# A sandwich block on eight cores: second projection in the other set of PSUM banks, layer norm by bank, last block in four pieces

**Profiler page.** The page is one execution under the profiler, slowest core; times in us unless marked ns, Lnnn a source line. Parts: engine busy times, 40 slices in busy tenths (PEclk is TensorE's granted clock), DMA queues, the critical chain, the costliest instruction groups (busy, mean ns, idle before and its releaser), DMA issues.

```text
span 1570.6 us, 31190 instructions; the slowest of 8 cores (1560.2 to 1570.6 us)
## 1 busy us (share of the span) xinstructions
PE 1410.1 (90%) x9224; PEld 808.0 (51%) x9224; DVE 1109.0 (71%) x2991; ACT 821.1 (52%) x1663; POOL 206.1 (13%) x375
## 2 busy tenths in 40 slices
PE   2678999999999999999999999757799999999994
PEld 1445656656656656656656656434344444444441
DVE  4868877778778778778778778744556665666654
ACT  3760677777767767767767777664011211112122
POOL 1000111211221221111212213211000000000000
PEclk9999999999999999999999999768899999999997
DMA  9634334534533623624615628835824243343211
GB/s 251 211 81 83 68 73 71 89 66 64 101 61 62 109 51 66 115 47 70 113 39 80 103 47 141 149 80 135 255 62 135 81 148 94 113 129 102 84 43 80
DMA packets 185459, 155.17 MB, mean 99 GB/s; under 512 B 168496, under 2 KB 168496, under 8 KB 176976
## 3 DMA queue, kind: packets, MB, share of 16 engines
q0 software_dynamic: 15984, 90.78, 25.6%
q1 hardware_dynamic: 169312, 62.40, 18.1%
HBM read 132.19 MB, written 29.36 MB: 103 GB/s over the span
## 4 chain that ended last, share of the span: by engine, by line
PE 69%; DVE 12%; issue 7%; DMA 5%; ACT 4%; SPq 1%; POOL 0%; ACTq 0%; DVEq 0%; POOLq 0%
PE P L355 31%; PE P L431 14%; PE P L445 14%; PE P L389 5%; PE P L406 5%; ACT XB L719 2%; DMA AFM<-xb 2%; DVE T L476 2%; DMA AFM<-OUTH 2%; DVE T L479 1%; DVE XB L589 1%; DVE QR L486 1%; DMA KFM<-QN 1%; ACT LNXT L689 1%; DVE QST L493 1%
## 5 line engine op out<-in xcount | busy, mean ns | idle before, releaser
L355 PE MATMUL P<-WH,LNXT 128*128 128x384 bf16 x4096 | 760.6, 327 | 47.9 <-ACT LNXT L689 27.1
L355 PEld LDWEIGHTS P<-WH,LNXT 128*128 128x128 bf16 x4096 | 395.6, 98 | 315.0 <-issue 65.5
L719 ACT ACTIVATE XB<-P 128x512 bf16<-128x512 f32 (+3 forms) x640 | 330.4, 522 | 26.2 <-PE P L389 18.7
L724 ACT ACTIVATE S4B<-XB 128x512 bf16<-128x512 bf16 (+3 forms) x375 | 217.8, 581 | 54.0 <-ACT XB L719 1.7
L431 PE MATMUL P<-LNXT,WH 128*128 128x512 bf16 x1024 | 229.7, 386 | 13.3 <-DVE QR L620 9.0
L389 PE MATMUL P<-QFM,KFM 128*128 128x512 bf16 (+3 forms) x640 | 226.6, 361 | 3.1 <-ACT XB L719 1.9
L445 PE MATMUL P<-SW,L2F 128*128 128x512 fp8e4 x1024 | 223.3, 379 | 0.0
L476 DVE TENSOR_TENSOR T<-P,CS 128x256 f32<-128x256 f32 x256 | 107.6, 420 | 114.0 <-PE P L355 113.0
L431 PEld LDWEIGHTS P<-LNXT,WH 128*128 128x128 bf16 x1024 | 101.6, 99 | 138.9 <-issue 22.5
L774 POOL TENSOR_TENSOR S4B<-S4B,TRI 128x128 bf16<-128x128 bf16 x160 | 80.4, 504 | 689.0 <-ACT S4B L724 680.5
L445 PEld LDWEIGHTS P<-SW,L2F 128*128 128x128 bf16 x1024 | 100.0, 98 | 121.0
(11 more groups left out here) (100 smaller groups left out, 1029.1 us busy)
## 6 DMA issues: line engine op xcount, KB each, us to landing
WH<-wqkv POOLq DMA_DIRECT2D x16, 1536.0 KB, 15.7
X<-xb POOLq DMA_DIRECT2D x9, 1024.0 KB, 5.4
out<-X POOLq DMA_DIRECT2D x9, 1024.0 KB, 4.6
XB<-fwt POOLq DMA_DIRECT2D x16, 512.0 KB, 8.8
LNXT<-wout POOLq DMA_DIRECT2D x16, 512.0 KB, 12.0
attn_sc<-AFM SPq DMA_DIRECT2D x15, 512.0 KB, 4.5
XB<-xb SPq DMA_DIRECT2D x7, 1024.0 KB, 7.1
out<-QR POOLq DMA_DIRECT2D x7, 1024.0 KB, 4.7
```

Of the source, the lines that this page charges most:

```text
L355: mm = t.matmul(PQ[m % 2][:, 0:384], LNXT[:, m * E + kc * 128:m * E + (kc + 1) * 128], WH[par][:, kc * 384:(kc + 1) * 384], start=(kc == 0 ...
L719: s.activation(S2B[u % 4][:, 0:nj], PS[u % 4][:, 0:nj], ACTF.Square).then_inc(s2, 1)
L724: s.activation(S4B[u % 8][:, 0:nj], S2B[u % 4][:, 0:nj], ACTF.Square).then_inc(s4, 1)
```

**Timings so far.**

- median of 3 runs: 1570.09 us (1568.87 to 1575.7)
- profiled execution: 1572.12 us; span of the slowest core 1570.6 us, of the eight 1560.2 to 1570.6
- TensorE, VectorE, ScalarE busy: 90%, 71%, 52%
- 1200 to 1500 us: TensorE, VectorE busy: 100%, 64 to 66%; granted clock 1.00
- joined stage: first matmul at 1090.6 us, last one ends at 1548.2 us
- load of the fifth block of x: lands at 36.3 us
- transposed input of the first feed-forward: issued at 1116.6 us; the slowest to land of the first three: 13.2 us
- last store (GpSimd's queue): 1 MB, issued at 1560.2 us, 4.2 us to landing

**Reference program.**

```python
# each core: x is [2048, 2048] f32; 16 heads of 128
a = layernorm(x) @ w_qkv               # q, k, v; rope on q and k, layernorm by head
s = tril((q @ k.T) ** 4)               # by head
attn = (s / s.sum(-1)) @ v
x = x + layernorm(attn @ w_out)        # "projection"
y = layernorm(x) @ (sign(weight) * alpha).T + bias    # "feed-forward"; alpha: mean |weight| by output
out = x + layernorm(y)
```

**Patch.** Projection 1 goes to the banks of the feed-forward (P1). The feed-forward's chain does bias and bn_stats bank by bank, and bn_aggr replaces the square on ScalarE. In the last block the shift of x, the last sum and the store are done in four pieces, stored through SyncE's queue. In the first stage the factors of block 0 are computed right after its statistics, not after those of block 1.

```diff
+        def proj_bank(c):
+            return P1 if c == 1 else P0
+        def pieces(c):
+            if c == MC - 1:
+                return [(MC - 1 + q, slice(q * 512, (q + 1) * 512)) for q in range(4)]
+            return [(c, slice(0, E))]
...
 # TensorE
                 if kind == "proj":
+                    bank = proj_bank(c)
                     w.wait_ge(*rows_landed(c))
-                    w.wait_ge(o1, c)
+                    if c == 1:
+                        w.wait_ge(oh, 256)
+                        w.wait_ge(alb, 2)
+                    else:
+                        w.wait_ge(o1, 1 if c == 2 else c)
...
                 else:
                     w.wait_ge(d_l2[c % 3], 16 * (c // 3 + 1))
                     w.wait_ge(alb, 2)
-                    w.wait_ge(oh, 256)
+                    w.wait_ge(o1, 2)
...
 # VectorE, first stage
-                if 1 <= k <= MC:
...
+                if 2 <= k <= MC:
+                    factors(k - 1)
                 if k < MC:
...
                     v.bn_aggr(XM[k % 2][:, 0:2], XST[:]).then_inc(xag, 1)
+                if k == 0:
+                    factors(0)
...
 # VectorE, feed-forward
                     for nb in range(4):
+                        cols = slice(nb * 512, (nb + 1) * 512)
                         w.wait_ge(pc, 4 * c + nb + 1)
                         w.wait_ge(fin, c)
...
+                        v.tensor_tensor(Y[:, cols], PC[:, cols], ALPHB[:, cols],
                                         AOT.mult).then_inc(mul, 1)
-                    w.wait_ge(mul, 4 * (c + 1))
-                    v.scalar_tensor_tensor(Y[:], Y[:], 0.0, ACC[:], AOT.add, AOT.add,
-                                           accum_out=cm[:, 0:1]).then_inc(yb, 1)
...
+                        w.wait_ge(mul, 4 * c + nb + 1)
+                        v.tensor_tensor(Y[:, cols], Y[:, cols], ACC[:, cols],
+                                        AOT.add).then_inc(yb, 1)
+                        w.wait_ge(yb, 4 * c + nb + 1)
+                        w.wait_ge(yag, c)
+                        v.bn_stats(YST[:, nb * 6:nb * 6 + 6], Y[:, cols]).then_inc(yst, 1)
+                    w.wait_ge(yst, 4 * (c + 1))
+                    v.bn_aggr(cm[:, 0:2], YST[:]).then_inc(yag, 1)
...
-                    w.wait_ge(xsh, c + 1)
-                    v.scalar_tensor_tensor(x[:], Y[:], cm[:, 3:4], x[:], AOT.mult,
-                                           AOT.add).then_inc(fin, 1)
+                    for n, cols in pieces(c):
+                        w.wait_ge(xsh, n + 1)
+                        v.scalar_tensor_tensor(x[:, cols], Y[:, cols], cm[:, 3:4], x[:, cols],
+                                               AOT.mult, AOT.add).then_inc(fin, 1)
...
 # ScalarE, feed-forward
-                    s.activation(JUNK[:], Y[:], ACTF.Square,
-                                 accum_out=cm[:, 1:2]).then_inc(ysq, 1)
...
+                    for n, cols in pieces(c):
+                        s.activation(x[:, cols], x[:, cols], ACTF.Identity,
+                                     bias=cm[:, 7:8]).then_inc(xsh, 1)
...
 # SyncE, at its end (GpSimd stores the other blocks)
+            c = MC - 1
+            for n, cols in pieces(c):
+                w.wait_ge(fin, n + 1)
+                y.dma_start(out=out_h[c * 128:(c + 1) * 128, cols], in_=X[c % 5][:, cols]
+                            ).then_inc(d_last, 16)
+            w.wait_ge(d_last, 64)
```

More of the change, by code:

```diff
@@ L197, in build_nc @@
         OST = TE(nc.sbuf_tensor("OST", [128, 24], F32))
+        YST = TE(nc.sbuf_tensor("YST", [128, 24], F32))
         BM = [TE(nc.sbuf_tensor(f"BM{i}", [128, 8], F32)) for i in range(5)]
@@ L266, in build_nc @@
             Y = TB(nc.sbuf_tensor("Y", [128, E], F32))
-            JUNK = TB(nc.sbuf_tensor("JUNK", [128, E], BF16))
             LN2C = [TB(nc.sbuf_tensor(f"LN2C{i}", [128, E], BF16)) for i in range(2)]
@@ L281, in build_nc @@
         d_out = [sem(f"d_out{i}") for i in range(5)]
+        d_last = sem("d_last")
         d_ct, d_st, d_tri = sem("d_ct"), sem("d_st"), sem("d_tri")
@@ L304, in build_nc @@
                                        sem("orc"), sem("l2c"))
-        mul, yb, ysq, cst, csd, xsh, fin = (sem("mul"), sem("yb"), sem("ysq"), sem("cst"),
-                                            sem("csd"), sem("xsh"), sem("fin"))
+        mul, yb, yst, yag, cst, csd, xsh, fin = (sem("mul"), sem("yb"), sem("yst"), sem("yag"),
+                                                 sem("cst"), sem("csd"), sem("xsh"),
+                                                 sem("fin"))
         s4_at = {}
@@ L431, in tensor_program @@
                             mm = t.matmul(
-                                PB[:, nb * 512:(nb + 1) * 512],
+                                bank[:, nb * 512:(nb + 1) * 512],
                                 AT[c % 3][:, kc * 128:(kc + 1) * 128],
@@ L494, in rope, with factors @@
                                QR[:, o:o + 128]).then_inc(qst, 1)
+            def factors(m):
+                xm = XM[m % 2]
+                w.wait_ge(xsd, m + 1)
+                v.reciprocal(xm[:, 3:4], xm[:, 2:3]).then_inc(xrc, 1)
+                w.wait_ge(xrc, m + 1)
+                v.tensor_scalar(xm[:, 4:5], xm[:, 0:1], xm[:, 3:4], -1.0, AOT.mult,
+                                AOT.mult).then_inc(xnm, 1)
             for k in range(MC + 3):
@@ L606, in vector_program @@
                 if kind == "proj":
-                    bm, om, x = BM[c % 5], OM[c % 2], X[c % 5]
+                    bm, om, x, bank = BM[c % 5], OM[c % 2], X[c % 5], proj_bank(c)
                     for nb in range(4):
@@ L611, in vector_program @@
                         v.bn_stats(BST[:, nb * 6:nb * 6 + 6],
-                                   PB[:, nb * 512:(nb + 1) * 512]).then_inc(bst, 1)
+                                   bank[:, nb * 512:(nb + 1) * 512]).then_inc(bst, 1)
                     w.wait_ge(bst, 4 * (c + 1))
@@ L619, in vector_program @@
                     w.wait_ge(*x_landed(c))
-                    v.scalar_tensor_tensor(x[:], PB[:], bm[:, 3:4], x[:], AOT.mult,
+                    v.scalar_tensor_tensor(x[:], bank[:], bm[:, 3:4], x[:], AOT.mult,
                                            AOT.add).then_inc(o1, 1)
@@ L641, in vector_program @@
                     for nb in range(4):
+                        cols = slice(nb * 512, (nb + 1) * 512)
                         w.wait_ge(pc, 4 * c + nb + 1)
                         w.wait_ge(fin, c)
-                        v.tensor_tensor(Y[:, nb * 512:(nb + 1) * 512],
-                                        PC[:, nb * 512:(nb + 1) * 512],
-                                        ALPHB[:, nb * 512:(nb + 1) * 512],
+                        v.tensor_tensor(Y[:, cols], PC[:, cols], ALPHB[:, cols],
@@ L655, in vector_program @@
-                    v.tensor_tensor(cm[:, 5:6], cm[:, 4:5], cm[:, 4:5],
-                                    AOT.mult).then_inc(cst, 1)
[L657 to L666, removed]
+                        w.wait_ge(mul, 4 * c + nb + 1)
+                        v.tensor_tensor(Y[:, cols], Y[:, cols], ACC[:, cols],
+                                        AOT.add).then_inc(yb, 1)
+                        w.wait_ge(yb, 4 * c + nb + 1)
@@ new lines, in vector_program @@
+                        w.wait_ge(yag, c)
+                        v.bn_stats(YST[:, nb * 6:nb * 6 + 6], Y[:, cols]).then_inc(yst, 1)
+                    w.wait_ge(yst, 4 * (c + 1))
+                    v.bn_aggr(cm[:, 0:2], YST[:]).then_inc(yag, 1)
+                    w.wait_ge(csd, c + 1)
+                    v.reciprocal(cm[:, 3:4], cm[:, 2:3]).then_inc(cst, 1)
+                    w.wait_ge(cst, 3 * c + 1)
+                    v.tensor_scalar(cm[:, 5:6], cm[:, 0:1], cm[:, 3:4], -1.0, AOT.mult,
+                                    AOT.mult).then_inc(cst, 1)
@@ L667, in vector_program @@
+                    w.wait_ge(cst, 3 * c + 2)
                     w.wait_ge(bnm, c + 1)
@@ L737, in scalar_program @@
                     cm, x = CM[c % 2], X[c % 5]
-                    w.wait_ge(yb, c + 1)
-                    w.wait_ge(ysq, c)
-                    stage_a_over(w)
-                    s.activation(JUNK[:], Y[:], ACTF.Square,
-                                 accum_out=cm[:, 1:2]).then_inc(ysq, 1)
-                    w.wait_ge(cst, 6 * c + 3)
-                    s.activation(cm[:, 6:7], cm[:, 2:3], ACTF.Sqrt,
+                    w.wait_ge(yag, c + 1)
+                    s.activation(cm[:, 2:3], cm[:, 1:2], ACTF.Sqrt,
                                  bias=cp(C_EPS)).then_inc(csd, 1)
-                    w.wait_ge(cst, 6 * c + 6)
-                    s.activation(x[:], x[:], ACTF.Identity,
-                                 bias=cm[:, 7:8]).then_inc(xsh, 1)
+                    w.wait_ge(cst, 3 * c + 3)
+                    for n, cols in pieces(c):
+                        s.activation(x[:, cols], x[:, cols], ACTF.Identity,
```

(10 more changed lines are left out.)

**After the run.** Faster: a run takes 1.2% less time than it did.

The changed kernel takes 1552.83 us (median of four runs) against 1570.55 us of the kernel before on the same chip. One of the four was disturbed (1662.06 us), and every ratio, mean and difference of times from here on leaves out such runs. The means are then 1552.3 us against 1571.4: ratio 0.9879, 95% interval 0.9849 to 0.9909, 19.1 us less. The profiled execution took 1553.65 us.

What follows compares the result with a forecast made beforehand. The prediction took TensorE to bound the joined stage, with idle time on the path only at its two ends. 1570.1 less 12.9 (start) and 6 (end) gave about 1551 us, between 1547 and 1559.

Steps and rivals of the forecast that it cites:

- The term for the start of the joined stage: Second projection in other banks: two 4.51 us waits go (9.0 us), slow restarts too (1.7 and 2.2 us); 12.9 us.
- the slow restart: Joined stage's start: 64 matmuls after each wait slowed by low granted clock; without pauses 1.7 and 2.2 us go.
- The end: From last matmul to span's end: shorter chain, 4.2 us, and smaller last store, some 2 us; together 6 us less.
- The chain by bank: Last matmul to last sum: work by bank, last passes overlapping in quarters, takes 7.3 us instead of 11.5; 4.2 less.
- The smaller last store: Program's end: last store shrinks from 1 MB (4.2 us) to 256 KB on the other queue; some 2 us less.
- The early factors of the first block: First stage: they gain nothing, as the chain there waits for the fifth block's load until 36.4 us.
- The strongest counter-case: VectorE's extra 3 us per row delays bank release, 1 us or more in 16 rounds: 1568; chances 0.04 within, 0.02 slower.

**Why the prediction was right, and where its parts were not.**

The forecast was 1551 us, 19 us less; measured were 1552.3 us (mean; the median of the four runs is 1552.83), 19.1 us less. That the total came so close is in part luck. The term for the start of the joined stage was right and well sized; at the program's end two steps erred by some 6 us each, in opposite ways, and a cost in the first stage had been put at nothing.

**The main cause is the second projection's own set of banks.** With nothing but that moved, the kernel took 1560.6 us against 1572.1 (ratio 0.9927, interval 0.9908 to 0.9947), 11.4 of the 19.1 us. In the kernel before, the second and the third projection each waited 4.51 us until VectorE had read the one set of banks that all projections shared. The feed-forward's banks were not yet in use by a feed-forward. With the second projection moved there, the first three run without a pause.

**The second half of that term, the slow restart, was right too.** It was said that the 64 matmuls behind each wait took 15.66 and 16.21 us instead of 13.98 because of the pause. The granted clock was 0.90 and 0.76 in the stretches 1104 to 1114 and 1124 to 1134 us, and 1.00 there after the change; behind a pause a stretch of matmuls starts 0.43 us apart, the rest of the row 0.22, so at 1.2 GHz and not at 2.4. With extra matmuls in the waits, the waits left as they are, both projections took 13.97 us, so the loads running then are not the reason. From the stage's first matmul to the first feed-forward, cores whose first projection ran at the fast pace took 53.95 us before, 50.77 with the waits filled and 41.44 after the change. Of the 12.5 us the clock was thus 3.2 and the waits 9.3; the forecast had 3.9 and 9.0. The slowest core gained 13.9: its two slow rows cost 3.9 us, and its first projection happened to run 0.7 us faster. The Trainium skill, "TensorE: Matmul & The Clock Gate", What's actually happening, says of TensorE that "the default state is throttled, and activity releases the throttle"; the traces here agree, with 15.66 us behind a pause and 13.97 us behind one that was filled.

**The end came out at 6.6 us less, 6 was forecast, but from other causes.** Two steps failed.

- *The chain by bank would shorten the way from the last matmul to the last sum from 11.5 to 7.3 us.* It lengthened it to 13.4. The forecast counted one bank's work and the tail of the chain behind the last matmul, as if three banks were done when the fourth arrives. But a block by bank costs VectorE 15.1 us (1520.2 to 1535.3 us in the changed kernel: four times 2.18, then the tail of the chain), and a feed-forward on TensorE 13.8. The last feed-forwards follow one another with no projection between, so VectorE fell behind: it finished the block before only 1.0 us ahead of the last matmul's end, and nearly all of the last block's four banks was left. The fourth bank was begun 5.8 us after that matmul; from there to the last sum it took 7.6 us, close to the 7.3 of the forecast. So the price was right and the start was wrong. The row-wide chain, at some 13.4 us a block, keeps up. With it put back into the changed kernel the last sum came 10.6 us after the last matmul, and the kernel took 1549.5 us (ratio 0.9857): this part of the change costs 2.8 us. One row-wide add with its sum takes 2.29 us, four adds by bank 2.77, and the statistics come on top with another 2.78, where ScalarE's square had taken 1.91. The Trainium skill, "VectorE: DVE Perf Modes", Rules for kernel authors, advises for chained VectorE operations to keep down the number of operations rather than of semaphores; this trace agrees, with 2.29 against 2.77 us.
- *The smaller last store would give some 2 us.* From the last sum to the end of the span it is 8.5 us less, and the size is the smaller part of it: with the store on SyncE, 4.3 us are left there when it is 1 MB whole and 2.4 in four pieces, about the forecast 2 us. The larger part the forecast left out. When GpSimd issued the last store, the core ended 6.2 us after the store had landed (issued at 1560.2, 4.2 us to landing, span to 1570.6). Issued by SyncE it ended 0.3 us after. With only that moved in the kernel before, the 1 MB left whole, the way from the last matmul to the end went from 22.4 to 15.7 us; with the four pieces given back to GpSimd in the changed kernel it went from 15.8 to 22.9. Nothing on the page names this time: the chain of waits ends with the store's issue. The sum to check was span's end less landing, which in the kernel before was 6.2 us.

**The early factors of the first block were said to gain nothing; they cost.** The reason given was that the chain there waits for the load of the fifth block of x, until 36.4 us. That load did not set the time: behind the second block, now at the slow pace, the third block's projection starts 7.1 us later instead of 5.5, and from there on each follows 5.5 us after the one before in both kernels. With the early factors undone the first stage ended at 110.4 us instead of 112.0 (medians of the cores). TensorE's early start ended in a wait, and a second block's projection ran at the slow pace (4.34 us instead of 2.76).

**The strongest counter-case did not come.** VectorE's extra work in every block would have had to hold up TensorE in all 16 rounds. In the rounds with a projection and a feed-forward TensorE takes 27.6 us, and VectorE has room (75% busy from 1200 to 1500 us after the change): from the first feed-forward to the last matmul it takes 400.7 us in both kernels.

Open is what GpSimd does in the 6 us, as the trace shows no instruction there; whether the issue or the wait for the landing brings them, as both were moved together; and why the joined stage begins up to 10 us apart on the eight cores, which moves the time of single runs by some us.

**What to carry to other kernels.**

Where one buffer is handed on at the start of a pipeline, look for one that its later user does not need yet; here the wait (9.3 us) and the slow restart of TensorE (3.2 us) went together. Splitting a chain into pieces did not shorten the end here, as the engine had not caught up with the work ahead of it: compare its time per block with TensorE's in the last blocks, not in the middle. Check the end of the span against the landing of the last store, and give that store to a queue that ends with it.

**What the runs showed of the hardware.**

- A core ended 6.2 us after its last store had landed when GpSimd had issued it (1 MB, and 256 KB pieces), and 0.3 us after when SyncE had (1 MB and 256 KB), on all eight cores alike. In the changed kernel GpSimd's own last store, issued at 1535.9 us and landed 4.5 us later, does not show in the span: 6.2 us after it is 1546.6, and the core ends at 1552.1.
- An earlier start of TensorE cost time in the first stage: with a pause behind it, the next work ran at the slow pace a second time (4.37 and 4.34 us for 16 matmuls of 384 columns; 2.76 at the fast pace).
- A quarter of a VectorE pass took more than a quarter of its time: the add took 0.69 us for 512 columns, and 2.29 with its sum for 2048.
